# Transformer layer on eight cores: value rounds, last divisions and second-norm sums placed elsewhere

**Profile.** How to read it: one execution, slowest core, us unless ns; L and a number is a source line. 1 busy time by engine, 2 the same in 40 slices (tenths; PEclk the granted TensorE clock), 3 DMA queues, 4 the chain that set the end, 5 groups by cost and what they waited for, 6 DMA issues and landing times.

```text
span 2972.8 us, 42624 instructions; the slowest of 8 cores (2948.9 to 2972.8 us)
## 1 busy us (share of the span) xinstructions
PE 2831.9 (95%) x15194; PEld 1301.8 (44%) x15194; DVE 1351.5 (45%) x1796; ACT 902.4 (30%) x980; POOL 178.9 (6%) x339
## 2 busy tenths in 40 slices
PE   4999989886999999999999999999999999999999
PEld 2444444442444444444444444444444444444444
DVE  5433334366744344446344455334333336444474
ACT  5699888884211111111111110111111111111100
POOL 0000000010111000000000000111000000000000
PEclk9999999998999999999999999999999999999999
DMA  7111122152675455556445477655444556555564
GB/s 166 16 23 27 25 35 41 44 118 63 123 130 77 69 100 101 101 101 147 97 96 96 96 170 188 104 78 75 78 96 96 97 100 145 101 102 102 101 159 130
DMA packets 107065, 283.47 MB, mean 95 GB/s; under 512 B 29168, under 2 KB 46704, under 8 KB 87152
## 3 DMA queue, kind: packets, MB, share of 16 engines
q0 software_dynamic: 47984, 202.20, 39.0%
q1 hardware_dynamic: 58880, 78.55, 9.1%
HBM read 439.63 MB, written 34.73 MB: 160 GB/s over the span
## 4 chain that ended last, share of the span: by engine, by line
PE 84%; DVE 5%; DMA 5%; issue 3%; ACT 2%; SPq 0%; DVEq 0%; ACTq 0%; POOLq 0%
PE ps_f L1217 55%; PE ps_f L1249 14%; PE ps_f L593 6%; PE ps_f L662 5%; PE ps_f L560 3%; ACT pbuf L740 2%; DMA mat<-bsp 1%; DMA xr<-xtm 1%; DMA raw<-w 1%; PE ps_f L506 1%; DVE sO L900 1%; DVE lnacc L144 1%; DMA rb<-dend 1%; PE ps_f L1077 1%; DVE sE L899 1%
## 5 line engine op out<-in xcount | busy, mean ns | idle before, releaser
L1217 PE MATMUL ps_f<-mat,wsum 128*128 128x512 bf16 x5760 | 1260.7, 380 | 12.7 <-DVE mat L1461 7.8
L1217 PEld LDWEIGHTS ps_f<-mat,wsum 128*128 128x128 bf16 x5760 | 563.9, 98 | 697.7 <-issue 22.6
L740 ACT ACTIVATE pbuf<-ps_f,cneg 128x1024 bf16<-128x1024 f32 x512 | 546.7, 1114 | 91.1 <-PE ps_f L560 84.9
L1217 PE MATMUL ps_f<-mat,raw 128*128 128x512 bf16 x2304 | 509.0, 379 | 0.0
L1249 PE MATMUL ps_f<-mat,raw 128*128 128x512 bf16 x2048 | 443.3, 379 | 3.8 <-DMA raw<-w 3.8
L593 PE MATMUL ps_f<-pbuf,v_sb 64*128 64x512 bf16 x2048 | 324.3, 382 | 39.5 <-DVE sO L900 37.6
L1217 PEld LDWEIGHTS ps_f<-mat,raw 128*128 128x128 bf16 x2304 | 225.5, 98 | 271.8 <-issue 0.2
L1249 PEld LDWEIGHTS ps_f<-mat,raw 128*128 128x128 bf16 x2048 | 199.9, 98 | 247.0 <-issue 7.0
L1524 DVE TENSOR_TENSOR c2buf<-ps_f,c2buf 128x512 f32<-128x512 f32 x72 | 49.8, 691 | 508.4 <-PE ps_f L1217 508.4
L1359 ACT ACTIVATE btile<-ps_f,sh_sb 128x512 bf16<-128x512 f32 x64 | 44.0, 687 | 599.4 <-PE ps_f L1217 599.4
L560 PE MATMUL ps_f<-q_sb,k_sb 64*128 64x512 bf16 x1024 | 205.2, 383 | 13.9 <-ACT pbuf L740 11.1
(11 more groups left out here) (146 smaller groups left out, 1807.7 us busy)
## 6 DMA issues: line engine op xcount, KB each, us to landing
raw<-h POOLq DMA_DIRECT2D x128, 1024.0 KB, 11.0
raw<-w POOLq DMA_DIRECT2D x128, 256.0 KB, 3.8
raw<-w POOLq DMA_DIRECT2D x16, 1024.0 KB, 12.6
bsp<-btile SPq DMA_DIRECT2D x60, 256.0 KB, 12.1
mat<-bsp SPq DMA_DIRECT2D x8, 1920.0 KB, 13.4
xr<-xtm SPq DMA_DIRECT2D x16, 512.0 KB, 11.4
rb<-dend SPq DMA_DIRECT2D x64, 128.0 KB, 4.7
xres<-xst POOLq DMA_DIRECT2D x32, 256.0 KB, 5.1
```

The costliest lines, as they stand in the source:

```text
L740: sc.activation(pbuf[:, (it % 6) * 1024:(it % 6 + 1) * 1024], ps_f[:, (it % 2) * 1024:(it % 2 + 1) * 1024], AF.Exp, bias=cneg[:, u:u + 1]) ...
L1217: ins = t.matmul(dst, wt[:, k * 128:(k + 1) * 128], mat[:, k * 512:(k + 1) * 512], start=(start and k == 0), stop=(k == NP - 1), skip_grou ...
```

**Old kernel.**

| what | value |
|---|---|
| time, median of 3 runs (range) | 2967.64 us (2966.21 to 2970.15) |
| profiled execution: time / span of the slowest core | 2974.35 / 2972.8 us |
| TensorE, VectorE, ScalarE busy | 2831.9, 1351.5, 902.4 us (95%, 45%, 30%) |
| exponentials (L740) | 512 of 1.114 us each |
| chain that ended last: PE, VectorE, DMA, issue, ScalarE | 84, 5, 5, 3, 2% |

**Reference program.**

```python
# L0_attn_x: (8, 2048, 1024); 16 heads of 64; hidden width 4096
x = x + attn(layernorm(x))       # softmax(q k^T / 8) v, then wo, bo
x = x + ffn(layernorm(x))        # layernorm over the 1024 features, eps 1e-5
def ffn(x):                      # weights ternary, one scale for each output
    h = silu(x @ w1.T * s1) * (x @ w2.T * s2)
    h = gelu(h @ h1.T * sh1)
    h = gelu(h @ h2.T * sh2)
    return h @ w3.T * s3
```

**Modification.** Five things are done together. The first value round of a block goes from its third step's slot to the next, the later ones follow one step further back, and two steps (8 and 11) catch up. The side schedule's pace, credit and places change, and the output products may start 9 steps earlier. The divisions of blocks 23 and 30 use an earlier reciprocal and come at step 15 of the next block; that of block 31 takes the reciprocal of the 64 replicated rows on VectorE, without DMA. The second norm's sums for half of its rows, and both its means and variances, go into the first w1, w2 products. At the start, the Newton step of a pair of chunks is placed before the next chunks' statistics, and weight loads wait for chunks 1 and 5.

```diff
+    sq3 = at("sq3", 195584, 4096, F32)
...
-        o_not_before = 25 * TC + 10
+        o_not_before = 24 * TC + 17
+        near = (23, NB - 2)
         def recip_at(I):
-            return 7 if I == NB - 1 else 10
-        pace = 2.0
+            return 7 if I - 1 in near else 10
+        pace = 2.1
...
-                credit = min(credit + pace * (s - last), 4)
+                credit = min(credit + pace * (s - last), 6)
-                    most = {2: 4, 3: 4, 9: 2}.get(s % TC, 3)
+                    most = {2: 4, 3: 5, 8: 1, 11: 1}.get(s % TC, 3)
...
+                    g.wait_ge(sem["x1"], 16)
                     load_w("k", 0)
                     load_w("q", 0)
-                    g.wait_ge(sem["x3"], 16)
+                    g.wait_ge(sem["x5"], 16)
                     load_v(0)
...
-                    den_rows(NB - 1)
-                    den_rep(NB - 1)
...
                         scores(it)
-                        if c == 2:
+                        if c <= 1 or c >= 12:
                             values(it - 3, True)
-                        elif c == 3:
-                            for x, r in side[it][:2]:
-                                side_round(x, r)
-                            values(it - 3, False)
-                            for x, r in side[it][2:]:
-                                side_round(x, r)
-                            continue
-                        elif 4 <= c <= 9:
+                            values(it - 2, False)
+                        elif c == 2:
+                            values(it - 3, True)
+                        elif c == 4:
+                            values(it - 4, False)
+                        elif 5 <= c <= 8:
+                            values(it - 5, True)
+                            values(it - 4, False)
+                        elif c >= 9:
                             values(it - 4, True)
                             values(it - 3, False)
-                        else:
-                            values(it - 3, True)
-                            values(it - 2, False)
                         for x, r in side[it]:
                             side_round(x, r)
-                        if c == 9:
+                        if c == 8:
+                            values(it - 4, True)
+                            values(it - 3, False)
+                        elif c == 11:
                             values(it - 3, True)
                             values(it - 2, False)
...
                         for c in (2 * b, 2 * b + 1):
+                            if c == 2 or (c % 2 == 1 and c > 3):
+                                newton(c // 2 - 1)
                             v.wait_ge(sem["x%d" % (c % 8)], 16 * (c // 8 + 1))
...
-                        else:
-                            newton(b - 1)
...
+                    def recip_last(hh):
+                        v.wait_ge(sem["ev"], 2 * NB)
+                        src = (sE if hh == 0 else sO)[(NB - 1) % 2]
+                        v.reciprocal(rb[hh * 64:hh * 64 + 64, :], src[64 - hh * 64:128 - hh * 64, :]
+                                     ).then_inc(sem["rl2"], 1)
                     def divide(I):
...
-                        v.wait_ge(sem["dc"], 32 * (I + 1))
+                        if I == NB - 1:
+                            v.wait_ge(sem["rl2"], 2)
+                        else:
+                            v.wait_ge(sem["dc"], 32 * (I + 1))
...
-                        if c == 8 and I >= 2:
+                        if c == 8 and I >= 2 and I - 2 not in near:
                             divide(I - 2)
...
-                        if I == NB - 1 and c == TC - 1:
+                        if c == TC - 1 and I - 1 in near:
                             divide(I - 1)
...
                         unit(x)
-                        if x == 0:
-                            recip(NB - 1)
-                        if x == 5:
+                        if x in (1, 2):
+                            recip_last(x - 1)
+                        elif x == 3:
                             divide(NB - 1)
-                        if x >= 1:
-                            unit_sums(x - 1)
-                        if x == 14:
-                            v.wait_ge(sem["l1"], 1)
-                            ln_mean_var(v, 1, 0, pbank(2), pbank(3), sem["l1r"])
-                    unit_sums(15)
+                        elif 4 <= x < 12:
+                            unit_sums(v, x - 4)
...
-                        if x == 12:
-                            t.wait_ge(sem["exp"], NS)
-                            ln1_sums(t, 0, 2)
...
                                 elif hf == 0 and q == 1:
-                                    t.wait_ge(sem["x2e"], 16 + 14)
-                                    ln1_sums(t, 1, 6)
                                     t.wait_ge(sem["x2e"], 32)
+                                elif hf == 0 and q in (3, 5):
+                                    t.wait_ge(sem["gate"], q - 1)
+                                    ln1_sums(t, (q - 3) // 2, 6)
...
-                                    elif second:
-                                        t.wait_ge(sem["l1r"], c + 1)
+                                    if second and c in (3, 5):
+                                        t.wait_ge(sem["l1r"], (c - 1) // 2)
...
+                                if hf == 0 and q < 4:
+                                    unit_sums(v, 8 + 2 * q)
+                                    unit_sums(v, 9 + 2 * q)
+                                if hf == 0 and q in (2, 4):
+                                    b = q // 2 - 1
+                                    v.wait_ge(sem["l1"], b + 1)
+                                    ln_mean_var(v, 1, b, pbank(6), pbank(7), sem["l1r"])
```

More of the change, by code:

```diff
@@ L213, in build_nc @@
                             break
-                    credit = min(credit + pace, 4)
+                    credit = min(credit + pace, 6)
                     s += 1
@@ L747, in _, with sq_at, unit_sums @@
                             sc.activation(lnv[0], lnv[0], AF.Exp, scale=-0.5).then_inc(sem["rl"], 1)
+                def sq_at(x):
+                    return sqt[:, (x % 2) * 512:(x % 2 + 1) * 512] if x < 8 else sq3[:, (x - 8) * 512:(x - 7) * 512]
+                def unit_sums(v, x):
+                    b, m = x // 8, x % 8
+                    sa = lnacc[1][:, b * 1024: b * 1024 + 512]
+                    qa = lnacc[1][:, b * 1024 + 512: b * 1024 + 1024]
+                    v.wait_ge(sem["x2e"], 16 + x + 1)
+                    if m == 0:
+                        vop(v, "tensor_copy", sa, x2p(2 + b, m))
+                    else:
+                        vop(v, "tensor_add", sa, sa, x2p(2 + b, m))
+                    v.wait_ge(sem["sqa"], x + 1)
+                    if m >= 1:
+                        v.wait_ge(sem["acc1"], 4 + x)
+                    sq = sq_at(x)
+                    if m == 0:
+                        v.tensor_copy(qa, sq).then_inc(sem["acc1"], 1)
+                    else:
+                        v.tensor_add(qa, qa, sq).then_inc(sem["acc1"], 1)
                 def ln_mean_var(v, h, b, p0, p1, done_sem):
@@ L1007, in unit @@
                                                ).then_inc(sem["x2e"], 1)
[L1009 to L1025, removed]
                     for x in range(16):
@@ L1046, in _ @@
                         sc.wait_ge(sem["x2e"], 16 + x + 1)
-                        if x >= 2:
+                        if 2 <= x < 8:
                             sc.wait_ge(sem["acc1"], 4 + x - 1)
@@ L1050, in _ @@
                             sc.wait_ge(sem["att"], NS)
-                        sc.activation(sqt[:, (x % 2) * 512:(x % 2 + 1) * 512], x2p(b, m), AF.Square
+                        sc.activation(sq_at(x), x2p(b, m), AF.Square
                                       ).then_inc(sem["sqa"], 1)
@@ L1228, in _ @@
                                     t.wait_ge(sem["xn0"], 16)
+                                    t.wait_ge(sem["exp"], NS)
                                 elif hf == 0 and q == 1:
-                                    t.wait_ge(sem["x2e"], 16 + 14)
-                                    ln1_sums(t, 1, 6)
                                     t.wait_ge(sem["x2e"], 32)
+                                elif hf == 0 and q in (3, 5):
+                                    t.wait_ge(sem["gate"], q - 1)
+                                    ln1_sums(t, (q - 3) // 2, 6)
                                 if hf == 1 and q == 0:
@@ L1321, in _ @@
                                 m = worder[q]
-                                if hf == 0 and q == 2:
+                                if hf == 0 and q == 6:
                                     sc.wait_ge(sem["va1"], 2)
@@ L1438, in _ @@
                                 ).then_inc(sem["gate"], 1)
[L1439 to L1446, removed]
+                                if hf == 0 and q < 4:
[5 more added lines that the diff above has]
```

(11 more changed lines are left out.)

**After the run.** The edit cost 0.52% of the run time.

The changed kernel is slower: its time stands to that of the kernel before as 1.0052, with a 95% interval of 1.0033 to 1.0072. By that ratio it takes 15 us more (0.0052 x 2967.6). In some executions the cores of one die get a lower clock and take longer; the times here are medians of the others: 2984.2 us for the changed kernel, 2967.6 us before, so 16.6 us apart.

The account below looks back on a forecast made before the run. TensorE, busy 95% of the span, was taken to set the time, so only its idle time could go. Terms 16 + 18 + 3 + 3 - 3 = 37 us off 2967.6 gave 2931 us, range 2914 to 2949.

Parts of the forecast that it names:

- Attention, 16 us gained: Blocks' ends in attention: value round one step later fills TensorE's 37.6 us of waits for sum-bank copies; 16 us back.
- roughly what it lacks: At a block's end, up to five side rounds and a score pair would roughly fill TensorE's 1.2 us copy wait.
- The wait as a price: Attention's block ends: 37.6 us of copy waits, 30 times, about 1.2 us a block, taken as mostly recoverable.
- exponentials soon bound the steps: Attention, 110 to 600 us: ScalarE busy 439 of 490 us, so exponentials limit steps without side rounds.
- End of attention, 18 us gained and 3 us of clock: Three gaps before output products, 19.8 us: 18 us recovered, plus 3 us from matmuls no longer at the lower clock.
- The 8.98 us: Gap before output products for block 31's division: a round trip through DMA, to be replaced by two 64x512 reciprocals.
- the sum: The forecast's added terms over the whole kernel: 37 us off 2967.6 us.
- the eight products: Output products before block 31's division is needed, 15.38 us, expected to cover both reciprocals at 3 us each.
- Start, 3 us gained: Kernel start: first rows wait 23.7 us; normalizing them before the next rows land gains 3 us, last rows setting the end.
- Second norm, 3 us lost: First w1, w2 products: they wait for second-norm sums behind VectorE's gate work, costing 3 us.
- The strongest way to no gain: Attention and output products: later values delay ScalarE, reciprocals near 12.8 us stall; about 2975 us, chance of slower 0.03.

**Why the prediction was wrong.**

The forecast was a gain of 37 us; the kernel lost 15. The main cause of the loss is VectorE's order at the ends of blocks 24 to 29, which the new side schedule brought about: three output products now end just as a block does (two did before), their norm sums stand ahead of the block's copies, and TensorE waits 3.5, 4.2 and 5.6 us on every core. With each of the three the granted clock falls: the windows of 5 us in which the waits end show 0.66, 0.66 and 0.50 on core 4, and over these six blocks the slowest core's mean clock is 0.92, where before it was 0.98. Those six blocks take 130.9 us where they took 115.6. With only these sums moved behind the copies they take 113.4 us, and the kernel takes 2965.1 us instead of 2984.2. With only the places of the side rounds put back, four products end at step 14 and still meet the copies, TensorE waits 1.9 to 2.9 us at each, and the six blocks take 132.6 us; that these waits cost it there too is argued, not shown. The Trainium skill, page "PSUM — Partial Sum Buffer", section "Engine vs sequencer instructions", says that VectorE's queue is strictly first in, first out; the trace agrees: at the end of block 27 the copies start at 647.18 us, as the last sum that stands before them ends, though the last value matmul into their banks had ended at 641.4 us.

Point by point:

- *Attention, 16 us gained.* This is the step that failed. It read: moving the first value round of a block one step later puts up to five side rounds and a pair of scores before the wait for the copies, "roughly what it lacks". It priced the move and took the side schedule as neutral, though the diff changes its pace, credit and places; where items end was never worked out. In fact blocks 1 to 29 lost 21.6 us (6.3 + 15.3). With the schedule's constants put back and the new value order kept, they took 545.6 us (428.7 + 116.9), 4.8 us less than before; besides the value order only the division of block 23 differs in these blocks. With the old value order in the changed kernel they took 3.9 us more. So the move itself was worth 4 to 5 us with either schedule, not 16, and the new schedule cost some 26 us (572.0 against 545.6).
- *The wait as a price.* About 1.2 us a block of waiting for copies was taken as time to be had. With the old value order put back in the changed kernel the waits rose from 29.3 to 51.4 us, and blocks 1 to 29 by only 3.9 us. The forecast did allow for a limit, that exponentials soon bound the steps, but far too little: TensorE's waits for exponentials are 12.2 us with the old value order and 18.7 us with the new.
- *Blocks 1 to 23.* They lost 6.3 us although few waits for copies are left there; with all of the schedule's constants put back they took 12.4 us less than in the changed kernel, with only the places of its side rounds put back 5.2 us less. Counted from the schedule that the kernel makes beforehand, the steps with six or more pairs of matmuls rise from 81 to 148 in these blocks, and side items that end at step 1 from 4 to 11, after which the next step or two have no side round. With only the places put back the items that end at step 1 are 4 again and the steps with six or more pairs 129, so 7.2 of the 12.4 us go with the larger pace and credit and not with items at step 1. How these cost the time, and which of the two counts the other 5.2 us belong to, stays open.
- *End of attention, 18 us gained and 3 us of clock.* The division of block 31 without DMA did what was said: the output products take 29.1 us instead of 38.1, of which 1.7 us are a pair of norm sums that only moved into the next stage. The granted clock rose too, as forecast, from 0.85 over the output products to 1.00 (slowest cores). The 8.98 us that the sum took for this gap was the slowest core's; the median core had 5.2 us there. Each reciprocal took 3.35 us (3 us was guessed), and both fit under the eight products. The wait for block 30's division went too. But the wait for its copies was to vanish and grew to 9.2 us, because VectorE still had first-norm pieces before them. With the copies moved ahead of nine pieces no such wait was left, but the division became late by 7.2 us, and the kernel took 2982.2 us: the pieces cost something in both places. The two stages gained 13.1 us (4.1 + 9.0), not 21.
- *Start, 3 us gained.* The first matmul came 5.7 us earlier (18.0 instead of 23.7), but block 0's copies started at 114.2 us as against 114.1 (the first scores, with which attention begins, at 91.5 as against 92.0 us; the start does not end near 78 us). The v weights, which now wait for a later chunk, held TensorE for 1.7 to 6.4 us on the eight cores, a wait that was not there before. That wait goes with the lost gain: in the profile with the old value order, whose start is the same program, six cores waited for these weights at most 1.7 us and reached block 0's copies at 109.4 to 110.6 us, and the two that waited 3.4 and 7.4 us at 114.6 and 116.2. No run moved these loads alone.
- *Second norm, 3 us lost.* It was 9.7 us, and mostly by another way. On core 4 TensorE waited 1.2 us for the norm's results, and two pairs of sums of 1.7 us, one of which was before among the output products, stand in this stage. Most of the rest is a meeting of DMAs that the sum did not have: the 2 MB store of the normalized rows moved from 837 to 874 us, beside a 1 MB load at 878 us, and one weight tile took 15.4 us to land, for which TensorE waited 5.4 us. With that load issued six product pairs later the stage took 232.1 us, 6.4 us less.

The strongest way to no gain that was named, exponentials held back by the ring of six slots and reciprocals near 12.8 us, did not happen: between 92 and 730 us ScalarE waited for value matmuls, which free the slots, 3.2 us in sum, and a reciprocal took 3.35 us.

**What to carry to other kernels.**

When a change touches a schedule, list where each item ends and lay the other engine's in-order work at that place beside what the first engine waits for there: here under five microseconds of off-path sums ahead of two copies, three times over, cost 17.5 us, more than the whole loss. A wait in the profile is a bound on the gain, not the gain; ask what the engine would do next if the wait were gone. Moving work later also moves its transfers, so look for what they will meet.

**What the runs showed of the hardware.**

A float reciprocal of 64x512 took 3.35 us on VectorE, where a copy of 128x512 took 0.68 us. The Trainium skill, page "VectorE: DVE Perf Modes", section "First, the fixed hardware budget", says that reciprocal is an iterated division with a repeat count of 8; the 4.9 times seen here (3.35 / 0.68) fit an iteration but do not show the count.

A weight tile of 256 KB lands in 3.6 us in the median of the changed kernel. Between 872 and 900 us, with a store of 2 MB and a load of 1 MB in flight, the median was 11.2 us. With the load issued later, the four tiles issued while the store was in flight took 4.9 to 9.8 us.

Behind waits of 3.5 to 5.6 us TensorE's granted clock fell to its lower level for a stretch: 0.50 over the 5 us that follow the wait of 5.62 us, in which 24 matmuls started, against 44 to 46 in 5 us at the higher level.
